# A five-stage image block on one core: gate constants in one load, spaced stores of folded weights, level tables on GpSimd, and loads ahead of stores in the expansion

### What is the reference?

```python
x = x + L0_conv(ln_c(x), ...)      # 1x1 expansion 48 -> 192, 3x3 depthwise, 8x8 fft weights, gelu gate, 1x1
t = t + L0_ffn(ln_t(t), ...)       # quantized 48 -> 192 -> 48 on tokens
x = x + L1_conv(ln_c(x), ...)      # two-level wavelet convolution, fused with a 5x5 depthwise base
t = t + L1_ffn(ln_t(t), ...)
# in L1_conv, at each level of the wavelet
t = dwconv(t, dw_w[l])                                   # 5x5
tm = einsum('coi,bcihw->bcohw', mix_w[l], tm) + mix_b[l]
t = coord_gate(t, cg_w1[l], cg_b1[l], cg_w2[l], cg_b2[l])  # relu and sigmoid of a linear map of the coordinates
ho = hl * hlow + (1 + hh) * (t - hlow)                   # strip pools along x, then y
vo = vl * vlow + (1 + vh) * (ho - vlow)
t = (t * bt + vo * gm) * attn * wscale[l]
# x is 4 x 48 x 128 x 128, float32
```

### What does the change do?

In the expansion, the small tables are loaded first and without waiting for the cleared buffers, and each refill of an input buffer is issued one half step earlier, ahead of the store of the half step before. In the gated stage, the gate constants come in one array of 128 rows in one transfer instead of 19, and GpSimd's stores of folded weights and zeros each wait for a later group of the convolution. The derived tables of the wavelet levels are computed by GpSimd at the end of that program, with the sigmoid of the fuse gate on ScalarE in the same stage, instead of by VectorE and ScalarE at the start of the wavelet stage. In the wavelet stage each slot's loads wait only for its own cleared rows, the constants are loaded after the first slot's data, and ScalarE's first step copies the low band before it builds its matrices.

```diff
@@ -174,8 +174,6 @@
         with nc.Block() as block:
             @block.sync
             def _(sp):
-                sp.wait_ge(ready, 1)
-
                 def load(i, u):
                     for h in range(2):
                         src = t["x"][2 * h + u].rearrange("c (s r) x -> c s (r x)", s=2)
@@ -191,25 +189,33 @@
                             sp.dma_start(dst, out[u][h][64 * s:64 * (s + 1)].rearrange("p (g c) x -> p g (c x)", c=GRP)
                                          ).then_inc(stored[u], 16)
+                sp.dma_start(table[:, :], t["kernels"]).then_inc(taps_in, 16)
+                sp.dma_start(fft[:, :], t["fftT"]).then_inc(taps_in, 16)
+                sp.dma_start(taps[:, :, :, :].rearrange("c a y x -> c a (y x)"), t["dw9"].rearrange("(a c) w -> c a w", a=2)
+                             ).then_inc(taps_in, 16)
                 sp.dma_start(center[:, :], const(t, "center")[0:CP]).then_inc(consts_in, 16)
+                sp.wait_ge(ready, 1)
                 load(0, 0)
                 sp.dma_start(average[:, :], const(t, "average")[0:CP]).then_inc(consts_in, 16)
                 for h in range(2):
                     sp.dma_start(win[PADH * h:PADH * h + C, :], t["winT"]).then_inc(consts_in, 16)
-                sp.dma_start(table[:, :], t["kernels"]).then_inc(taps_in, 16)
-                sp.dma_start(fft[:, :], t["fftT"]).then_inc(taps_in, 16)
-                sp.dma_start(taps[:, :, :, :].rearrange("c a y x -> c a (y x)"), t["dw9"].rearrange("(a c) w -> c a w", a=2)
-                             ).then_inc(taps_in, 16)
                 load(0, 1)
                 for u in range(2):
                     sp.sem_inc(stored[u], 64)
-                with sp.Fori(0, N - 1) as i:
+                def refill(i, u):
+                    sp.wait_ge(centered, SUBS * (2 * i + u) + SUBS)
+                    load(i + 1, u)
+
+                refill(0, 0)
+                with sp.Fori(0, N - 2) as i:
+                    refill(i, 1)
+                    store(i, 0)
+                    refill(i + 1, 0)
+                    store(i, 1)
+                refill(N - 2, 1)
+                for i in range(N - 2, N):
                     for u in range(2):
-                        sp.wait_ge(centered, SUBS * (2 * i + u) + SUBS)
-                        load(i + 1, u)
                         store(i, u)
-                store(N - 1, 0)
-                store(N - 1, 1)
                 for u in range(2):
                     sp.wait_ge(stored[u], 64 * (N + 1))
...
-        xy, cg_w1, cg_b1 = k.sb("xy", [128, 3, NT]), k.sb("cg_w1", [128, 2, HD]), k.sb("cg_b1", [128, 2])
-        cg_w2, cg_b2 = k.sb("cg_w2", [128, 2, FFN]), k.sb("cg_b2", [HID, 2, 2])
+        maps = k.sb("maps", [128, sum(CG_COLS.values())])
+
+        def cg_part(name, n):
+            return maps[:, columns_of(CG_COLS, name)].rearrange("p (n w) -> p n w", n=n)
+
+        xy, cg_w1, cg_w2, cg_b2 = (cg_part(name, n) for name, n in (("xy", 3), ("w1", 2), ("w2", 2), ("b2", 2)))
+        cg_b1 = maps[:, columns_of(CG_COLS, "b1")]
         hid = [k.sb(f"hid{j}", [128, NT]) for j in range(3)]
         stage = k.sb("stage", [HID, len(JOBS), 2 * NT])
-        coords_in, maps_in, hidden, relued, gated, gate_ready, gates_out = (
-            k.sem(n) for n in ("coords_in", "maps_in", "hidden", "relued", "gated", "gate_ready", "gates_out"))
+        maps_in, all_in, fuse_ready, hidden, relued, gated, gate_ready, gates_out = (
+            k.sem(n) for n in ("maps_in", "all_in", "fuse_ready", "hidden", "relued", "gated", "gate_ready", "gates_out"))
...
                 for p in range(2):
                     sp.sem_inc(stored[p], 16)
+                sp.dma_start(maps[:, :], t["cg_maps"]).then_inc(maps_in, 16)
                 load_weights(0, 0)
                 load_data(0, 0)
...
-                pe.wait_ge(coords_in, 16 * 10)
+                pe.wait_ge(maps_in, 16)
...
-                pe.wait_ge(maps_in, 16 * 9)
                 pe.wait_ge(relued, 3)
...
-                for g in range(4):
-                    act.dma_start(cg_w1[HD * g:HD * g + 2, :, :], t["cg_w1T"]).then_inc(coords_in, 16)
-                    act.dma_start(xy[HD * g:HD * g + 2, 0:2, :],
-                                  t["coords0"].rearrange("k (n g x) -> k n g x", n=2, g=4)[:, :, g]).then_inc(coords_in, 16)
-                for g in range(2):
-                    act.dma_start(xy[HD * g:HD * g + 2, 2, :], t["coords1"][:, NT * g:NT * (g + 1)]).then_inc(coords_in, 16)
                 load_act_tables(nc, act, SIGMOID)
-                act.wait_ge(maps_in, 16 * 9)
+                act.wait_ge(maps_in, 16)
...
+                act.wait_ge(all_in, 16)
+                fuse_gate = everywhere_all(tab["everywhere"], "fuse_gate")
+                act.activation(fuse_gate, fuse_gate, ACT.Sigmoid).then_inc(fuse_ready, 1)
                 load_act_tables(nc, act, GELU)
                 act.sem_inc(gelu_ready, 2)
...
-                for g in range(4):
-                    pool.dma_start(cg_b1[HD * g:HD * (g + 1)], t["cg_b1"]).then_inc(maps_in, 16)
-                    pool.dma_start(cg_w2[HD * g:HD * (g + 1)], t["cg_w2T"]).then_inc(maps_in, 16)
-                pool.dma_start(cg_b2[:, :, :], t["cg_b2"]).then_inc(maps_in, 16)
+                pool.dma_start(tab["everywhere"][:, :, :], t["wav_all"].partition_broadcast(128)).then_inc(all_in, 16)
                 pool.wait_ge(gates_out, 16 * 2 * len(JOBS))
-                pool.wait_ge(out_ready, 2 + 8)
-                wavelet_weights(nc, pool, t, tab, k, stage)
+                wavelet_weights(nc, pool, t, tab, k, stage, lambda n: pool.wait_ge(out_ready, 2 + 8 * n))
+                pool.wait_ge(fuse_ready, 1)
+                wavelet_tables(pool, tab, k)
...
+def wavelet_tables(pool, tab, k):
+
+    levs, everywhere, coefs, up_cols0, up_cols1 = (tab[n] for n in ("levels", "everywhere", "coefs", "up_cols0", "up_cols1"))
+    hh, vh, prod, hdif, vdif, wf = (k.sb(n, [128, 2, C]) for n in ("hh", "vh", "prod", "hdif", "vdif", "wf"))
+    chain = Chain(pool, k.sem("table_step"), 0)
+
+    def both(make):
+        for l in range(2):
+            x = make(l, lambda name: levs[l][:, :, columns_of(LEVEL_COLS, name)].rearrange("p c o -> p (c o)"))
+        chain.link(x)
...
+    both(lambda l, col: pool.tensor_scalar(hh[:, l], col("hori_high"), 1.0, None, ALU.add))
+    both(lambda l, col: pool.tensor_scalar(vh[:, l], col("vert_high"), 1.0, None, ALU.add))
...
+    for e in range(2):
+        for a in range(2):
+            x = pool.tensor_tensor(
+                up_cols1[:, :, 2 * e:2 * e + 2, 2 * a:2 * a + 2], low_cols,
+                ih[1][:, :, 2 * e + a].unsqueeze(2).unsqueeze(3).broadcast_to([128, C, 2, 2]), ALU.mult)
+    chain.link(x)
...
-def wavelet_weights(nc, pool, t, tab, k, stage):
+def wavelet_tables(pool, tab, k):
...
     chain.link(pool.memset(zero[:, :, :], 0.0))
+    pace(1)
     for first, rows in ((0, TOP), (TOP + H, TOP), (2 * TOP + H, YROWS - 2 * TOP - H)):
         pool.dma_start(t["xp"][:, first:first + rows].rearrange("c y e b x -> c (y e b x)"),
                        zero[:, 0:rows].rearrange("c y w -> c (y w)")).then_inc(weights_out, 16)
-    pool.wait_ge(tables_in, 16 * 22)
+    pool.wait_ge(tables_in, 16 * 21)
...
     for r in range(2):
+        pace(2 + r)
         pool.dma_start(t["wav_front"][:, r, :, 2 * STRIP:7 * STRIP], image0[:, :, :, :].rearrange("c p t i -> c p (t i)")
                        ).then_inc(weights_out, 16)
     pool.wait_ge(weights_out, 16 * 6)
...
     for q in range(4):
         at = q * 4 * 20 * LINE1 + 4 - q
+        pace(4 + q)
         pool.dma_start(t["wav_lines"][:, at:at + 4 * 20 * LINE1 - 4], flat[:, 4:]).then_inc(weights_out, 16)
     pool.wait_ge(weights_out, 16 * 10)
...
-                for dst, name in ((box0, "box0"), (eye, "eye"), (box1, "box1"), (rows0, "rows0"), (rows1, "rows1")):
-                    sp.dma_start(dst[:, :], const(t, name)).then_inc(consts_in, 16)
-
                 def load_strips(i, u):
...
-                sp.wait_ge(cleared, 1)
                 for u in U:
+                    sp.wait_ge(padded[u], 1)
                     load_strips(0, u)
+                    load_conv1(0, u)
                     load_gates(0, u)
-                    load_conv1(0, u)
                     load_halves(0, u)
+                    if u == 0:
+                        for dst, name in ((box0, "box0"), (eye, "eye"), (box1, "box1"), (rows0, "rows0"), (rows1, "rows1")):
+                            sp.dma_start(dst[:, :], const(t, name)).then_inc(consts_in, 16)
                 def step(front, tail, done):
...
-                act.activation(everywhere_all(everywhere, "fuse_gate"), everywhere_all(everywhere, "fuse_gate"),
-                               ACT.Sigmoid).then_inc(fuse_ready, 1)
...
-                act.wait_ge(consts_in, 16 * 5)
-                act.wait_ge(tables_ready, 1)
                 for u in U:
                     load_conv1(0, u)
-                matrices_of(0, 0)
```

(116 more changed lines are left out.)

### What did one profiled run look like?

The page is one execution under the profiler, slowest core; times in us unless marked ns, Lnnn a source line. Parts: engine busy times, 40 slices in busy tenths (PEclk is TensorE's granted clock), DMA queues, the critical chain, the costliest instruction groups (busy, mean ns, idle before and its releaser), DMA issues. The chain is left out here.

```text
span 2704.7 us, 62201 instructions
## 1 busy us (share of the span) xinstructions
PE 2289.2 (85%) x21290; PEld 1246.6 (46%) x21290; DVE 1528.8 (57%) x2692; ACT 1125.6 (42%) x2338; POOL 443.6 (16%) x677
## 2 busy tenths in 40 slices
PE   5677749859998799999869999999975999688887
PEld 2334325647776333333336676666651232233332
DVE  3344421101112577777658888888861455477776
ACT  4344412101111688888723222322210121477776
POOL 7510001510000000000024444444420000000000
PEclk9888857979999899999969999999986899799998
DMA  6987875987773677777556666666636999233332
GB/s 137 260 226 213 230 217 188 311 252 277 272 274 133 125 145 145 150 144 144 109 110 149 149 139 140 146 149 144 138 100 128 237 266 255 76 105 105 105 105 76
DMA packets 533431, 457.77 MB, mean 169 GB/s; under 512 B 316712, under 2 KB 445680, under 8 KB 529970
## 3 DMA queue, kind: packets, MB, share of 16 engines
q1 hardware_dynamic: 462738, 424.85, 61.8%
q0 software_dynamic: 6032, 23.54, 3.4%
q10 hardware_dynamic: 64560, 7.92, 2.2%
HBM read 271.56 MB, written 186.40 MB: 169 GB/s over the span
## 5 line engine op out<-in xcount | busy, mean ns | idle before, releaser
L593 PE MATMUL gate_ps<-gate_data,gate_wt 64*64 64x289 f32 x6144 | 392.1, 412 | 48.3 <-DVE gate_out L654 29.3
L593 PEld LDWEIGHTS gate_ps<-gate_data,gate_wt 64*64 64x64 f32 x6144 | 296.7, 135 | 144.8 <-issue 64.4
L654 DVE TENSOR_TENSOR gate_out<-gate_gelu,gate_ps 128x578 f32<-128x578 f32 x96 | 72.2, 756 | 413.9 <-PE gate_ps L593 342.8
L943 ACT CAST mix_h<-mix_bank 96x512 f16<-96x512 f32 x512 | 267.6, 593 | 6.3 <-PE mix_bank L894 2.5
L1600 POOL TENSOR_TENSOR wav_diag<-wav_eye,wav_coefs 128x256 f32<-128x256 f32 x96 | 77.4, 827 | 885.8 <-DVE wav_up_cols L1680 816.3
L631 ACT ACTIVATE gate_gelu<-gate_ps 128x578 f32<-128x578 f32 x96 | 62.7, 653 | 372.0 <-PE gate_ps L593 321.8
L2020 PE MATMUL fus_bank<-fus_xt,fus_taps 76*32 76x512 f32 x1344 | 164.0, 641 | 29.0 <-DMA fus_shift<-gate_shift 24.6
L286 DVE COPY exp_out<-exp_y 128x384 f32<-128x384 f32 x192 | 102.8, 567 | 150.6 <-PE exp_y L249 148.9
L1025 DVE TENSOR_SCALAR mix_hb<-mix_h,mix_b1q 96x1024 f16<-96x1024 f16 x256 | 122.7, 479 | 93.6 <-ACT mix_h L943 93.6
L894 PE MATMUL mix_bank<-mix_xq,mix_w1q 112*96 112x512 fp8e5 x512 | 143.5, 382 | 29.1 <-ACT mix_h L943 23.0
L1033 DVE CAST mix_hq<-mix_hb 96x2048 fp8e5<-96x2048 f16 x128 | 156.5, 1223 | 19.5 <-DVE mix_hb L1025 16.4
(11 more groups left out here) (227 smaller groups left out, 4016.2 us busy)
## 6 DMA issues: line engine op xcount, KB each, us to landing
y<-exp_out SPq DMA_DIRECT2D x64, 816.0 KB, 12.2
gate_data<-y SPq DMA_DIRECT2D x24, 2176.0 KB
g<-gate_out SPq DMA_DIRECT2D x48, 578.0 KB, 4.4
mix_sc<-g SPq DMA_DIRECT2D x31, 816.0 KB
gate_wt<-wm SPq DMA_DIRECT2D x96, 256.0 KB, 8.8
wav_strips<-xp SPq DMA_DIRECT2D x96, 204.0 KB, 3.9
wav_halves<-xp SPq DMA_DIRECT2D x48, 340.0 KB
init<-wav_init SPq DMA_DIRECT2D x48, 268.0 KB, 2.4
```

What stands on the lines that cost most here:

```text
L593: mm = pe.matmul(banks(a, v)[64 * g:64 * (g + 1), r], wt[q][64 * r:64 * (r + 1), 2 * a + g, n, :], src, start=n == 0, stop=n == 3)
L943: act.copy(h16[at.pair][:, m, h, :], bank[(2 * m + h) % len(bank)][0:HID, :]).then_inc(h16_ready, 1)
```

### What were the times without the change?

| | us |
|---|---|
| time, median of 3 runs (range) | 2696.87 (2694.13 to 2699.63) |
| profiled execution, its own time | 2706.45 |
| profiled execution, span | 2704.7 |
| TensorE busy | 2289.2 (85%) |
| VectorE, ScalarE, GpSimd busy | 1528.8, 1125.6, 443.6 |
| TensorE's idle time before the centring of the expansion, ended by the load of the input | 71.7 |
| first matmul of the expansion | 16.3 from the start |
| last store issued in the expansion, first load of the gated stage | 368.4, 380.1 |
| expansion from 60 to 200 us: DMA share, GB/s | 0.91, 242 |
| interval between stores of the gated stage: usual, from 480.2, from 555.9 | 7.8, 15.2, 38.2 |

### What was predicted before the run?

Five stages run one after another, so gains at a stage's edge or in a TensorE wait reach the end. Terms 15 + 2 + 12 + 30 + 8 = 67 us, less a few for contention, gave 2634 us, from 2608 to 2664.

### Did it help?

The edit saved 2.7% of the run time.

The changed kernel takes 2630.15 us, the median of four executions, against 2695.96 us before: ratio 0.9733, 95% interval 0.9678 to 0.9787, so 57 to 87 us less. The profiled execution of the kernel after has a span of 2623.1 us, 81.6 less than that of before.

A forecast was written before the change was run, and what follows sets the result against it.

The forecast's parts named there:

- 15 us from the order: Expansion: loads issued ahead of stores take away part of TensorE's 71.7 us wait on loads, estimated at 15 us.
- where the DMA share was above 0.9: Expansion, 60 to 200 us: loads ahead of stores gain little there; no separate size given.
- The term for the steady part: Expansion, 200 to 350 us: neither DMA (0.78 busy) nor TensorE is full; loads ahead gain within the 15 us.
- the forecast's way to a slower kernel: Expansion: loads ahead delay each of 16 stores about 5 us, 80 us lost against 52 won, 2725 us; slower 0.04.
- The gate constants: Gated stage: one load ahead of the others lands near 388 us instead of near 400, gaining 12 us.
- The forecast's chain of about 7 us: Gated stage: small operations before the first gate row's store at 408.3 need about 7 us, so constants came near 400.
- Spacing the stores of folded weights: Gated convolution: seven spaced stores mostly fit in the DMA slack, winning 30 of 38 us lost in gaps.
- The wavelet stage: Front convolution: the 7.08 us wait for the low band's copy goes, with some 3 us of earlier strips, net 8 us.

### Why the time was as forecast and two of its terms were not

**The main cause is the order of loads and stores in the expansion.** Of some 66 us gained, 41 come from SyncE issuing each input load ahead of the store of the half step before: with that alone changed, the kernel took 2653.5 us against 2694.2, and the gated stage's first load went out at 339.1 us instead of 380.1. With it alone put back, the changed kernel took 2656.8 against 2630.2 in another series, 27 us more: the expansion lost 38 us (first load at 372.6 instead of 334.6), but in that execution the convolution behind it was 10 us shorter (412.6 against 422.8), which no run explains. Before, SyncE issued a load, waited for the results of the half step (11.5 us at 257.5), stored them, and only then could issue the next load. In that wait nothing new was queued: the DMA engines' rate fell to 6, 0 and 0 GB/s once in every second half step, and TensorE then waited for the load, 71.7 us in all. After, the DMA share of the steady expansion is 0.97 instead of 0.81, and a half step takes 15.3 us instead of 19.5.

**The forecast saw this wait and sized it too small.** It expected 15 us from the order, "part" of the 71.7, and judged that little could be won where the DMA share was above 0.9. The second held: by the store of the seventh half step only 9.5 us were won (181.9 us instead of 191.4). The term for the steady part was mis-sized in two ways. There the wait did not shrink, it vanished, and a half step became 4.2 us shorter, which is 34 us over the last eight of the 16. About 3 of the 4.2 us are this wait (12.6 us in four half steps). That the DMA engines could carry it was to be read before: 215 GB/s at a share of 0.81 would be 265 at full share. And TensorE itself became quicker: for the same 321 matmuls of four half steps it was busy 61.9 us before and 57.2 after, 15.5 and 14.3 us in a half step, as the granted clock rose from 0.89 to 1.00 when it no longer stopped for loads; that is 1.2 of the 4.2 us. Before, four matmuls right behind a wait of 6.4 us for a load took 3.75 us, at the lower of the clock's two levels (1.2 GHz), and four like them without such a wait 1.88, at the upper (2.4 GHz). The Trainium skill, "TensorE: Matmul & The Clock Gate", Part 1, says that a gate sets the array's clock by how busy TensorE has recently been; by that, a wait taken away pays twice, and these two stretches agree. What ends the gain is TensorE, which in the steady part waits for others 5.4 us of 98.5. In the part from 60 to 175 us it is the DMA engines, at 0.96, with GpSimd's weight stores beside them, and there 38.8 us of waits for stores are left. This is the forecast's way to a slower kernel, loads ahead that hold stores back: it is there, but smaller than the 71.7 us of waits that it replaced.

**The gate constants came out as forecast**: 10.5 us against 12. With one transfer the first matmul of the gate maps began 6.6 us after the stage's first load instead of 17.1, and the chain behind it, up to the first store of the convolution, kept its length (43.8 us against 43.9). From the stage's first load to the first store of the convolution took 48.6 to 50.6 us in six executions with the one transfer, and 61.0 and 63.7 in two without. The forecast's chain of about 7 us from the constants to the first stored gate row was 11.1 us before and 12.6 after, which hardly changes the term, as it stands on both sides.

**Spacing the stores of folded weights was forecast at 30 us and gave about 4 in the profile.** The forecast read one gap of 38.2 us beside a later DMA share of 0.69 and concluded that the same stores, spread out, would fit in the slack. The gap did go, but where 15.2, 14.2 and 38.2 us had stood between stores, there were now five intervals of 14 to 21 us. Nor was it spacing that removed it: with the stores unspaced in the changed kernel no interval was above 18 us; what made the difference there is open. Unspaced, the convolution took 419.9 us from first to last store, spaced 422.8 twice (and 412.6 once), with the stores held back until after it 390.6; each of these is one profiled execution. So spacing left their cost of 22 to 32 us as it was. The slack was there, but at another time. The convolution's traffic comes in fours: SyncE issues 4.25 MB of data at each fourth group, and the change released each store of 1.1 to 1.5 MB 1.7 to 6.4 us ahead of such a load. Released two groups later, halfway between two data loads, the same stores, with the work of GpSimd behind them, cost 6.9 us (397.5 against 390.6), and the kernel took 2610.2 us against 2635.2 on the same chip. That this also beats unspaced stores in the whole time is not shown: both kernels stood at 0.97 of the kernel before, on two chips. A mean share of 0.69 over 300 us did not show when the engines were full. How the delay reached TensorE is shown in part: VectorE waited up to 16.3 us for its own store of results to land before it could write the buffer again, and the median landing of the data loads was 19.3 us up to 700 us, 15.9 with the stores moved and 16.0 with them held back. The rest of TensorE's pauses carries no name in the profile. The Trainium skill, "DMA: Bandwidth & Descriptors", "Issuing engines are not separate DMA queues", says that transfers started by SyncE, ScalarE and GpSimd run on the same 16 engines and interleave; the kernel before agrees, where four stores of GpSimd beside the convolution stretched the landing of its result stores to 39.1 us (median of two), from the 4.4 of the whole stage.

**The wavelet stage came out as forecast**: 9.4 us against 8. The first second-level matmul comes 6.4 us earlier; it no longer waits for the copy of the low band but for 1.22 us on VectorE. The stage took 645.1 to 649.9 us in six executions with the change, and 657.5 and 656.4 in two without. The tables on GpSimd took 14.7 us beside the gated convolution; that they cost nothing there was not tested by itself.

That the total was met is luck: the errors have opposite signs, 28 us too little for the expansion, 26 too much for the gated convolution. 12.5 us more of the difference between the two profiled executions lie in stages that were not changed, at a granted clock about 0.01 higher, and are not the change's.

### What carries over to other kernels?

A queue that issues a load and then waits for results before it stores them leaves the DMA engines with nothing to do; look for slices in which their rate falls to zero, and issue the next load ahead of that wait. The whole of TensorE's wait on loads can then go, and time at the lower clock with it. Spreading side transfers in time did not help here as long as they went out with the main traffic's loads: choose their release against that traffic's own period, and judge the slack by slices shorter than this period, not by a mean over the stage.

### What was not expected of the hardware?

With the waits for loads gone, the granted clock in the steady expansion was 1.00 instead of 0.89, and TensorE's busy time for the same matmuls was 7.5% less (14.3 us of a half step against 15.5). The same six large stores lengthened the convolution by 29 us back to back, by 22 to 32 us released with the data loads, and by 6.9 us halfway between these, each against one execution without them beside it.
